# A stepwise recurrence with wide products in place of column groups, a masked product for the block edge, and predictions summed in two column groups of 64

### Which function is being tuned?

```python
def _mlp(params, z):
    W0, W1, P0, P1 = params
    h = jax.nn.silu(z @ W0 + z @ P0)
    return h @ W1 + h @ P1

def loss_fn(params, kk, vv):
    return jnp.mean((_mlp(params, kk) - vv) ** 2)

def step(carry, xs):
    cp, cm = carry
    k_t, v_t, q_t, a_t, th_t, e_t = xs
    g = jax.vmap(jax.grad(loss_fn))(cp, k_t, v_t)
    nm = m * e_t - th_t * g          # for each parameter
    np_ = p * (1.0 - a_t) + nm
    out_t = jax.vmap(_mlp)(np_, q_t)
    return (np_, nm), out_t
_, ys = jax.lax.scan(step, (cur_p, cur_m), xs)
```

### What was edited?

- The gradient's products for the next step and for steps seven or more ahead become one matmul each, with all 128 columns of `drow` as weights, in place of four with 32 columns (`add_gradient_whole`).
- Minus v goes through the rows 4 to 11 of `psP` with one matmul ahead of the step's SiLU (`minus_v`), and from there through `prow` and a larger selector; the four matmuls with `vrow` go. The product with `Yrow` becomes one matmul, that with `prow` four (two column groups of 64) in place of eight. The transpose of h is folded into the transpose of the slopes, with one more SiLU on ScalarE.
- Gradient rows go by DMA into a ring of two blocks (`Dring`), and a block later, by other DMAs, into `Drow`. At the end of a block, two matmuls with masked coefficients (`edge_own`) add them to the first 4 steps of the next block; the other 12 steps follow in its steps 1 and 2. Older rows are multiplied ahead, in steps 7 to 14 of each block from the second on. The first weights of the next block move from steps 7, 12, 13, 14 to steps 3 to 6.
- The coefficients of the edge are stored to and loaded from a new DRAM table.

```diff
+def store_edges(nc, e, CW, CE, c, part, stored):
+
+    R, row, slot, k = part
+    t = slice(CH * c + CH, CH * c + 2 * CH)
+    for s in range(2):
+        e.dma_start(CE[c, :, slot:slot + k, s, :].rearrange("b k t -> k b t"), CW[row:row + k, R, :, s, t]).then_inc(stored, 16)
+
+
+def copy_parts(c):
+
+    return [(b, *part) for part in product_parts(c) for b in range(B)]
...
+                for c in range(2):
+                    for part in product_parts(c):
+                        store_edges(nc, e, CW, CE, c, part, ahead)
...
-    FIRST = (AHEAD, 12, 13, 14)
+    FIRST = (3, 4, 5, 6)
+    EDGE = 4
+    COPY = 1
...
+        Hrow, Yrow = sb("h_rows", [128, HID]), sb("y_rows", [128, 2 * D])
         Drow = sb("d_rows", [TL, 2, B, HID])
+        Dring = [sb(f"d_ring{q}", [128, HID]) for q in range(2)]
+        edge, edge_own = sb("edge", [128, 2, CH]), sb("edge_own", [128, CH, B, 2])
...
+        def copied(c):
+
+            return 16 * sum(len(copy_parts(a)) for a in range(min(c, NCH - 2)))
...
+                keep(sel_v[:, :].rearrange("p (b s) -> p b s", s=2), ALU.is_equal, -4, 1, [[-1, B], [-128, 2]])
+                keep(v_at[:, :], ALU.is_equal, 4, 1, [[-1, 12]])
+                then(e.tensor_tensor(sel_st[:, :], sel_st[:, :], sel_v[:, :], ALU.add))
...
+                def edge_weights(c):
+
+                    e.wait_ge(raw_in, RAW_DMA * (c + 1))
+                    e.wait_ge(gathered, c + 1)
+                    e.tensor_tensor(edge_own[:, :, :, :], ap(edge, 0, [1, CH], [0, B], [CH, 2]),
+                                    own_batch[:, :].unsqueeze(1).unsqueeze(3).to_broadcast([128, CH, B, 2]), ALU.mult).then_inc(edge_set, 1)
...
+                        if i == CH - 3:
+                            edge_weights(c)
...
-                    e.tensor_copy(ap(Ycol, k, [CH, B]), ap(ycur, B * (t % 2), [1, B])).then_inc(y_kept, 1)
+                    e.tensor_copy(Ycol[0:D, :, k], ycur[0:D, t % 2, :]).then_inc(y_kept, 1)
...
+            def load_edge(e, c):
+                e.dma_start(edge[:, :, :].rearrange("p s t -> p (s t)"), CE[c].rearrange("b k s t -> (b k) (s t)")).then_inc(raw_in, 16)
...
+                        e.wait_ge(edge_set, c)
+                        load_edge(e, c)
...
+                    if c + 3 < NCH and 7 <= i < 7 + len(product_parts(c + 2)):
+                        store_edges(nc, e, CW, CE, c + 2, product_parts(c + 2)[i - 7], stored)
+                        n_stored += 2
...
-                    e.dma_start(bass.AP(Yrow, k * D, [[CH * D, B], [1, D]]), yrow[:, t % 2, :]).then_inc(y_in[t % 2], 16)
+                    e.dma_start(bass.AP(Yrow, k * 2 * D, [[CH * 2 * D, B], [1, 2 * D]]), yrow[:, t % 2, :]).then_inc(y_in[t % 2], 16)
                     e.wait_ge(back, t + 1)
                     e.wait_ge(h_out, t + 1)
                     if m + 1 < NB and BW - LAG <= r < BW - 1:
                         e.wait_ge(new_terms, 8 * m + (6 if r == BW - LAG else 8))
-                    e.dma_start(bass.AP(Hrow, k * HID, [[CH * HID, B], [1, HID]]), hrow[:, t % 2, :]).then_inc(h_in[t % 2], 16)
+                    e.dma_start(bass.AP(Hrow, k * HID, [[CH * HID, B], [1, HID]]), hrow[HROW:HROW + 2 * B, t % 2, :]).then_inc(h_in[t % 2], 16)
                     e.wait_ge(d_ready, t + 1)
                     if i == CH - 1:
-
-                        e.wait_ge(gathered, c + 2)
+                        e.wait_ge(gathered, c + 1)
+                        if c:
+                            e.wait_ge(kept_in, copied(c))
                     for j in QUAD:
-                        e.dma_start(Drow[t % TL:t % TL + 1, t // TL, j % 2:B:2, HALF * (j // 2):HALF * (j // 2) + HALF], drow[32 * j:32 * j + 4, t % 2, :]).then_inc(d_in[t % 2], 16)
+                        e.dma_start(bass.AP(Dring[q], (CH * (j % 2) + k) * HID + HALF * (j // 2), [[2 * CH * HID, 4], [1, HALF]]), drow[32 * j:32 * j + 4, t % 2, :]).then_inc(d_in[t % 2], 16)
+                    if 0 < c < NCH - 1 and COPY <= i < AHEAD - 1:
+                        if i == COPY:
+                            landed(e, d_in, D_DMA, CH * c + CH - 1 - CH)
+                        parts = copy_parts(c - 1)
+                        n = -(-len(parts) // (AHEAD - 1 - COPY))
+                        for b, R, row, slot, rows in parts[n * (i - COPY):n * (i - COPY) + n]:
+                            e.dma_start(Drow[row:row + rows, R, b, :], Dring[(c - 1) % 2][CH * b + slot:CH * b + slot + rows, :]).then_inc(kept_in, 16)
                     if t == 0:
-                        e.wait_ge(ahead, 16 * (len(product_parts(1)) + len(weight_parts(1))))
+                        e.wait_ge(ahead, 16 * (3 * len(product_parts(1)) + 2 * len(product_parts(0)) + len(weight_parts(1))))
                         load_raw(e, 1)
                         load_v(e, 1)
+                        load_edge(e, 0)
...
+                        e.activation(ap(hsp, HROW, [1, 2], [2, B]), streams(x)[:, :, :, 0], ACT.Silu).then_inc(h_spread, 1)
...
-                        e.wait_ge(h_turned, t + 1)
                         e.wait_ge(turned, t + 1)
                         if t >= 2:
                             landed(e, h_in, H_DMA, t - 1)
-                        copy(hrow[:, t % 2, :], psH).then_inc(h_out, 1)
+                        copy(hrow[:, t % 2, :], psSp[0:32, :]).then_inc(h_out, 1)
...
-                        copy(yrow[:, t % 2, :], psYr[:, 0:D]).then_inc(y_out, 1)
+                        copy(yrow[:, t % 2, :], psYr).then_inc(y_out, 1)
...
+                def edge_terms(c, hf, lo, hi):
+
+                    return e.matmul(outputs(c + 1)[:, lo:hi, hf, :], Dring[c % 2][:, HALF * hf:HALF * hf + HALF],
+                                    edge_own[:, lo:hi, :, :].rearrange("p t b s -> p t (b s)"), start=False, stop=True, skip_group_check=True)
+
+                def block_whole(c, R, b):
+
+                    for hf in range(2):
+                        e.matmul(outputs(c)[:, :, hf, 2 * b:2 * b + 2], Drow[:, R, b, HALF * hf:HALF * hf + HALF],
+                                 CW[:, R, b, :, CH * c:CH * c + CH].rearrange("p s t -> p t s"), start=False, stop=True, skip_group_check=True)
+
+                def minus_v(t):
+
+                    c, i = divmod(t, CH)
+                    if i == 0:
+                        e.wait_ge(v_in[c % 2], V_DMA * (c // 2 + 1))
+                    e.matmul(psP[low(0, 12), :], v_at[:, :], vrow[c % 2][:, D * i:D * i + 2 * D], start=True, stop=False)
+
+                def add_gradient_whole(t, lo, hi):
+
+                    q, k = place(t)
+                    return e.matmul(bank[q][:, 32 * (k + lo):32 * (k + hi)], drow[:, t % 2, :],
+                                    Cm[q][:, SLOTS[k] + lo:SLOTS[k] + hi, :].rearrange("p t s -> p (t s)"), start=False, stop=True, skip_group_check=True)
+
                 def add_gradient(t, lo, hi):
 
                     q, k = place(t)
...
 
                     last = CH - place(t - 1)[1] if t else 1
 
+                    minus_v(t)
                     e.wait_ge(h_ready, t + 1)
                     if r == 0 and m:
                         e.wait_ge(new_state, 6 * m)
...
                             for g in QUAD:
                                 own = HSTEP * (4 * g + 2 * u + hf) - 2 * u
                                 mm = e.matmul(psP[low(g, 4), :], hdiag[:, own:own + 4], SM[now][:, hf, 2 * g + u, :],
-                                              start=(hf == 0 and u == 0), stop=(hf == 1 and u == 1))
+                                              start=(g > 0 and hf == 0 and u == 0), stop=(hf == 1 and u == 1))
                         if hf:
                             mm.then_inc(forward, 1)
                             break
...
                     if t < L:
                         if t:
                             e.wait_ge(y_out, t)
-                        e.transpose(psH, ap(hdiag, 0, [HSTEP, 2 * B]), ident[:, :]).then_inc(h_turned, 1)
+                        e.wait_ge(h_spread, t + 1)
                         e.wait_ge(sloped, t + 1)
                         e.transpose(psSp, hsp[:, :], ident[:, :]).then_inc(turned, 1)
 
-                    part = lambda g: slice(32 * (g % 2), 32 * (g % 2) + 32)
+                    halves = (slice(0, D), slice(D, 2 * D))
                     e.wait_ge(weighed, t + 1)
-                    if i == 0:
-                        e.wait_ge(v_in[c % 2], V_DMA * (c // 2 + 1))
-                    for g in QUAD:
-                        e.matmul(psY[grp(g), :], vrow[c % 2][:, D * i:D * i + D][:, part(g)], sel_v[:, :], start=True, stop=False)
                     landed(e, y_in, Y_DMA, t)
-                    for g in QUAD:
-                        e.matmul(psY[grp(g), :], Yrow[:, part(g)], scm[:, :], start=False, stop=False)
+                    e.matmul(psY, Yrow[:, :], scm[:, :], start=True, stop=False)
                     e.wait_ge(rowed, t + 1)
                     for v in range(2):
-                        for g in QUAD:
```

(75 more changed lines are left out.)

1 line of the change is left out of this document (removed).

### Where does the old version spend its time?

How to read it: one execution, slowest core, us unless ns; L and a number is a source line. 1 busy time by engine, 2 the same in 40 slices (tenths; PEclk the granted TensorE clock), 3 DMA queues, 4 the chain that set the end, 5 groups by cost and what they waited for, 6 DMA issues and landing times. The chain is left out here.

```text
span 1806.4 us, 98069 instructions; the slowest of 8 cores (1786.7 to 1806.4 us)
## 1 busy us (share of the span) xinstructions
PE 1530.2 (85%) x43269; PEld 984.0 (54%) x43269; DVE 666.0 (37%) x2411; ACT 488.2 (27%) x2122; POOL 488.0 (27%) x955
## 2 busy tenths in 40 slices
PE   5888546288989899998988898989899999998898
PEld 2555314155566566665655555656566565665632
DVE  7445567323333233332332323323233233332243
ACT  3234324122222222222222222222222222222154
POOL 0000211452423333424324142332332424320010
PEclk9789655599999999999999999999999999999789
DMA  1000001300000000000000000000000000000100
GB/s 32 1 1 2 5 2 52 55 10 9 9 10 8 10 8 10 9 10 8 10 8 10 8 10 9 9 10 8 10 8 10 9 10 8 9 8 8 25 1 12
DMA packets 50940, 20.34 MB, mean 11 GB/s; under 512 B 36742, under 2 KB 49110, under 8 KB 50518
## 3 DMA queue, kind: packets, MB, share of 16 engines
q1 hardware_dynamic: 49062, 13.51, 3.9%
q10 hardware_dynamic: 1456, 0.56, 0.2%
HBM read 7.98 MB, written 1.48 MB: 5 GB/s over the span
## 5 line engine op out<-in xcount | busy, mean ns | idle before, releaser
L1978 PE MATMUL rec_bank<-rec_state,rec_h_diag 128*4 128x128 f32 x7968 | 300.2, 273 | 50.3 <-ACT rec_h_diag L1779 45.3
L2025 PE MATMUL rec_bank<-rec_state_turned,rec_y_diag 128*4 128x128 f32 x7936 | 282.8, 272 | 15.4 <-DVE rec_y_diag L1880 10.7
L1946 PE MATMUL rec_bank<-rec_c_own,rec_d_row 128*32 128x32 f32 (+8 forms) x4984 | 227.5, 266 | 23.1 <-DVE rec_d_row L1892 18.7
L1650 POOL COPY rec_h_cols<-rec_h_diag 128x16 f32<-128x16 f32 x248 | 52.4, 211 | 651.3 <-PE rec_bank L1988 651.3
L1978 PEld LDWEIGHTS rec_bank<-rec_state,rec_h_diag 128*4 128x4 f32 x7968 | 169.7, 86 | 92.1 <-ACT rec_h_diag L1779 70.5
L2025 PEld LDWEIGHTS rec_bank<-rec_state_turned,rec_y_diag 128*4 128x4 f32 x7936 | 168.2, 85 | 89.7 <-DVE rec_y_diag L1880 81.3
L1768 ACT ACTIVATE rec_h_row<-rec_bank 16x128 f32<-16x128 f32 x248 | 66.3, 267 | 430.1 <-PE rec_bank L1995 377.8
L1604 POOL TENSOR_TENSOR rec_c_own<-rec_c_raw,rec_sel_row 128x512 f32<-128x512 f32 (+3 forms) x240 | 174.1, 733 | 0.0
L1946 PEld LDWEIGHTS rec_bank<-rec_c_own,rec_d_row 128*32 128x32 f32 x4984 | 108.8, 110 | 80.1 <-DVE rec_d_row L1892 37.2
L1768 ACT ACTIVATE rec_y_row<-rec_bank 8x64 f32<-8x64 f32 x248 | 52.9, 213 | 364.7 <-PE rec_bank L2042 364.7
L1863 DVE SCALAR_TENSOR_TENSOR rec_om<-rec_h_diag,rec_tg 128x16 f32<-128x16 f32 x248 | 44.7, 180 | 229.8 <-ACT rec_tg L1781 229.8
(11 more groups left out here) (385 smaller groups left out, 2566.8 us busy)
## 6 DMA issues: line engine op xcount, KB each, us to landing
rec_d_rows<-rec_d_row SPq DMA_DIRECT2D x992, 2.0 KB
rec_y_rows<-rec_y_row SPq DMA_DIRECT2D x248, 2.0 KB
rec_h_rows<-rec_h_row SPq DMA_DIRECT2D x248, 8.0 KB
tab_gates_all<-between_gates_by_batch SPq DMA_DIRECT2D x8, 248.0 KB
tok_xin<-in_x_dram SPq DMA_DIRECT2D x2, 512.0 KB, 5.0
rec_ab_col<-between_ab SPq DMA_DIRECT2D x2, 512.0 KB
moe_wr<-in_L_ffn_W_dram SPq DMA_DIRECT2D x2, 512.0 KB
rec_c_raw<-between_c_windows SPq DMA_DIRECT2D x60, 8.0 KB
```

Of the source, the lines that this page charges most:

```text
L1650: e.tensor_copy(ap(Hcol, k, [B * CH, 2], [CH, B]), by_key).then_inc(h_kept, 1)
L1946: mm = e.matmul(bank[q][grp(j), 32 * (k + lo):32 * (k + hi)], drow[:, t % 2, 32 * j:32 * j + 32], Cm[q][:, SLOTS[k] + lo:SLOTS[k] + hi, :] ...
L1978: mm = e.matmul(psP[low(g, 4), :], hdiag[:, own:own + 4], SM[now][:, hf, 2 * g + u, :], start=(hf == 0 and u == 0), stop=(hf == 1 and u == 1))
L2025: e.matmul(psB[low(2 * hf + v, 4), :], ydiag[:, v, 4 * u:4 * u + 4], SMT[now][:, 2 * u + v, hf, :], start=(u == 0), stop=False)
```

### How fast was the old version?

| | |
|---|---|
| median of 3 runs (lowest to highest) | 1809.36 us (1804.54 to 1811.19) |
| the profiled execution: time, span | 1808.18 us, 1806.4 us |
| span over the 8 cores | 1786.7 to 1806.4 us |
| the recurrence, first to last SiLU | 359.4 to 1671.2 us |
| TensorE matmul (PE) busy | 1530.2 us, 85%, 43269 instructions |
| VectorE (DVE), ScalarE (ACT), GpSimd (POOL) busy | 666.0, 488.2, 488.0 us |
| DMA | 50940 packets, 20.34 MB |
| granted clock, 370 to 1580 us | 1.00 |

### Did it help?

The kernel now needs 2.2% more time.

The changed kernel takes 1845.84 us (median of 4, 1843.04 to 1863.28), the kernel before 1808.46 us beside it. The ratio is 1.0219 (95% interval 1.0157 to 1.028): about 37 us slower by the medians. The forecast was 1812 us with a range up to 1838.

What follows compares the result with a forecast made beforehand. The prediction took the recurrence, a chain of 248 steps, as the bound: removed TensorE records pay only where it waits for them. Gains of 33 us and costs of 37 us nearly cancel, giving 1812 us, range 1782 to 1838.

Steps and rivals of the forecast that it cites:

- The wide gradient product saves nothing, as its column count stays: Gradient product made one wide matmul: claimed to save nothing because the column count stays; no cost was entered.
- The sum of the predictions with 8 wider records: On the chain, 0.32 us for 16 records: 8 wider ones estimated 0.03 us less, 7 us gained in 248 steps.
- At a block's end 17 us were to be gained: Block's end: four records of 64 columns take 0.3 us where 128 took 1.41; fifteen ends gain about 17 us.
- 5 us in pauses: Pauses called issue, 8.6 us on one line alone, should shrink with the number of records: 5 us gained.
- First weights and older blocks would no longer meet in the same steps: Block steps: first weights and older blocks' products no longer fall in the same steps, 4 us gained.
- Minus v ahead of the SiLU's product: About 0.2 us each, hidden in plain steps, exposed in 60 steps after first weights and 51 renewing state: 22 us cost.
- The edge's 192 columns in steps 1 and 2: Steps 1 and 2 of a block: 192 columns on top of 256 cost 0.3 us each, 9 us.
- SyncE's further DMAs: SyncE's queue: loads, stores and copies on top of six DMAs a step, where y rows are awaited, cost 6 us.
- The strongest way to the other side: Chain held by number of records, not columns: costs fall to some 10 us, gains stand, about 1785 us; faster 0.40.

### Why was the prediction wrong?

The change was forecast to cost and gain about the same, 1812 us; it made the kernel 37 us slower (ratio 1.0219, interval 1.0157 to 1.028). **The main cause is that wide weight loads stand on the chain of every step.** A product with 128 columns of weights needs two loads that follow each other, 0.30 us for both, where eight loads of 32 columns in four column groups took about 0.16 us. The kernel before with nothing but the wide product for the next step was 1.1% slower (interval 0.7 to 1.5%), and with nothing but the sum in two column groups 0.9% slower (0.5 to 1.3%). The changed kernel with both made narrow again lost 38 us of its chain (the stretches of all steps without pauses) and 16 us of its time by the ratios, 19 by the medians.

The second cause is SyncE's queue: without the 120 copies of gradient rows the changed kernel was 18 us quicker, 1.2% slower than the kernel before (0.6 to 1.7%), and the DMA of the y rows, which had been issued some 0.35 us late in steps 2 to 5, was on time again. Taken out of the changed kernel, the two causes give back about the same time; the loads are called the main one because they alone made the kernel before slower by 1.1% and 0.9%. Both taken out together was not tried. The runs show that the width of the product is the cause; that within a wide product it is the load is read from the load times in the traces and has no run of its own.

- *"The wide gradient product saves nothing, as its column count stays", so it was entered at no cost.* This step failed. I counted the columns that stream through, and not the columns of weights to load. The release of the next SiLU took 0.39 us from the gradient row with four narrow products, and 0.50 us with one wide: 0.11 us in nearly every step of the changed kernel, about 27 us. In the kernel before with the wide product alone it was up to 0.24 us where narrow products ran just ahead of it. The trace of the kernel before held the sign of it: a transpose with 128 columns of weights loads for 0.149 us, a product with 4 columns for 0.086. The Trainium skill, "TensorE: Matmul & The Clock Gate", section "LDWEIGHTS (loading the stationary operand)", makes the time of a load its columns divided by 1.2, in ns, whatever the number of rows. By that rule I estimate 107 ns for 128 columns and 0.21 us for two loads in sequence; the traces agree that more columns take longer, but show 0.30 us for the pair, and 0.086 us for a load of 4 columns, far over the rule.
- *The sum of the predictions with 8 wider records was to be 0.03 us shorter a step, 7 us in all.* This step failed in sign. It is 0.07 us longer a step, about 17 us: 0.41 us for 8 records of 64 columns, 0.32 us for 16 of 32. Fewer records did not make it shorter.
- *At a block's end 17 us were to be gained, and 5 us in pauses.* The mechanism held and the size was too small. Steps 15 and 0 of the blocks gave back 28.7 and 21.5 us, 4.0 us of which belong to the moved first weights. Besides the 128 records themselves, pauses of TensorE went with them, which the trace of the kernel before had shown as "issue" (8.6 us on one line, and a pause of 0.98 us in the product that followed one block's end). In step 0 the stretch from SiLU to the scaled rows was 2.58 us in the median and is 1.50 us now.
- *First weights and older blocks would no longer meet in the same steps, 4 us gained.* The sums show no such gain. The steps that follow the first weights lost 17.3 us where these were taken away, and where they were put cost 32.4 us, of which 13.6 us are minus v's: 18.8 us against 17.3.
- *Minus v ahead of the SiLU's product was to cost 22 us, hidden in plain steps and exposed behind the first weights and the renewal of the state.* This held. With minus v put back, the stretch from SiLU to the scaled rows lost 25.0 us: 0.02 us in plain steps (those without first weights or renewal), and 0.22 us in steps behind the first weights, which take 1.97 us there against 1.52 us in a plain step; the rest lies mostly where the state is renewed. What the prediction did not see is that the move had a use: with minus v back, the kernel was another 1.4% slower, since the wide product with the rows of y then no longer ended in time and held up the sum by 0.28 us in a step.
- *The edge's 192 columns in steps 1 and 2, 0.3 us each.* About right: the stretch to the next SiLU is 0.23 us longer there, 6.9 us in 30 steps, the wide product for the next step included.
- *SyncE's further DMAs, 6 us.* The mechanism was right and the term mis-sized. The wait for the rows of y in step 1 grew by 13.7 us, of which 6.9 us went when the edge's load was issued later (no change in the time could be shown for it); leaving out the copies took 15.9 us from the steps and about 18 us from the time. Together some 23 us in the traces, nearly four times the term.
- *The strongest way to the other side was that the chain is held by the number of records, with 1785 us.* The runs rule this out for the chain: both changes that removed records from the kernel before made it slower.

The terms do not add up, since waits fill in for each other. Without pauses the changed kernel's chain is 64 us longer (1236.1 to 1300.5 us), and its pauses are 28 us shorter (65.5 to 37.9 us). Narrow products shortened the chain by 37.6 us and brought 20 us of pauses back, 12 of them ahead of the spread prediction, where the rows of y are awaited. That a quicker step leaves SyncE's queue less time would explain it, and is not shown by a run of its own.

What stays open: why pauses shrink so much with few records less. The kernel before with only the wide product had 3.4% fewer matmul records (6 of about 174 a step), and its pauses fell from 65.5 to 36.0 us. Whether it is the number of records or the longer step that hides them was not separated. Nor was it tried why a product is held up by products of another width just ahead of it: 64 columns behind 32 by 0.09 us for the sum, 128 behind 32 by 0.13 us for the gradient, and narrow behind wide by some 0.2 us in steps 0 to 2, where narrow products released the SiLU 0.09 us later than a wide one in place of 0.11 us earlier.

### What carries over to other kernels?

On a chain of small products, price a matmul by the weight loads that follow once its input is ready, and then by the columns that stream: here four narrow column groups, whose loads overlap, beat one wide product with a quarter of the records by 0.11 us a step. Look also at the width of the products just ahead. Fold products into wide ones only where they wait for something else anyway, or in bulk work such as a block's edge, where it gained some 46 us here. Before adding DMAs to a queue that serves every step, add up its issue times against the length of a step; here 3.4 us of 4.8 were taken, and two more DMAs took 1.16 us of the rest.

### What did the runs show of the hardware?

Two weight loads of 128 columns in sequence took 0.30 us, eight of 64 in two column groups 0.31 to 0.32 us, sixteen of 32 in four column groups 0.22 us, eight of them 0.16 us. Of the 64-column loads there are half as many as of 32-column ones for the same products, and they still take longer. Products of another width just ahead added 0.09 to 0.2 us to a product on the chain, narrow ahead of wide and wide ahead of narrow alike. The Trainium skill, "TensorE: Matmul & The Clock Gate", section "Architectural detail: the array is 16× 32×32, not 1× 128×128", says that one 32×32 part of the array can multiply while others are still loading weights. The trace agrees that the parts work apart, and shows it of the loads themselves: sixteen of them take 0.22 us, though each takes 0.11 us.
